# Scans kept out of the sort's first 24 steps, and a search's first level worked out by products

## What was changed

Steps 0 to 23 of the sort get no scans; the number for each element sorted in the later steps is worked out over those steps alone (still 5 in each turn, none in the last 32 steps). The search of the last edges has one level of fetches less. The last keys of all 1,600 rows are loaded in the setup and compared with the nodes, and the number of rows below each node is summed by 26 products on TensorE; GpSimd fetches the keys from the start of the sort's stage, and VectorE counts them after step 30 in place of step 65. The tables for it, which the later search after the sort also uses, are made in the setup.

```diff
-SEARCH_ROWS, SEARCH_KEYS, QUIET = 35, 65, 32
+SEARCH_KEYS, EARLY, QUIET = 30, 24, 32
 SR, SC = 64, E // 64
-KR, KC, KT = 1600, 125, 40
+KR, KC, KL = 1600, 125, 13
...
             def _(sp):
                 marks.load(sp)
                 ends.load(sp)
-                ends.store(sp)
...
             @block.gpsimd
             def _(pool):
+                ends.tables.make()
...
             @block.vector
             def _(dve):
+                ends.blank_rows()
...
                 marks.compare(dve)
-                ends.count_blocks(dve)
-                marks.weigh(dve)
+                ends.split_rows(dve)
+                marks.weigh(dve, lambda: ends.keep_rows(dve, p_rows[:, :]))
 
             @block.tensor
             def _(pe):
                 pe.wait_ge(made, 5)
+                ends.sum_rows(pe, p_rows[:, :])
                 marks.turn(pe)
...
     busy = len(steps) - QUIET
-    turns = sum(1 for what in steps[:busy] if what[0] == "turn")
-    work = sum(sum(ops_of(what)) for what in steps[:busy] if what[0] != "turn")
+    turns = sum(1 for what in steps[EARLY:busy] if what[0] == "turn")
+    work = sum(sum(ops_of(what)) for what in steps[EARLY:busy] if what[0] != "turn")
     rate, credit, at, out = (SCANS - (IN_TURN + 1) * turns) / work, 0.0, 0, []
 
     def take(k):
...
         return range(at - k, at)
 
     for i, what in enumerate(steps):
-        if i >= busy:
+        if i < EARLY:
+            out.append([])
+        elif i >= busy:
             out.append([take(SCANS)])
         elif what[0] == "turn":
             out.append([take(at % 2), take(IN_TURN)])
...
                 ends.clear()
-                firsts.make()
...
-                ends.fetch_rows(pool)
                 ends.fetch_keys(pool)
...
-                    if i == SEARCH_ROWS:
-                        ends.count_rows(dve)
                     if i == SEARCH_KEYS:
                         ends.count_keys(dve)
...
-    def weigh(self, dve):
+    def weigh(self, dve, beside):
...
         nc.vector.memset(self.cscan[:, 0:1], 0.0).then_inc(self.walls, 1)
+        beside()
         dve.wait_ge(self.cturn, 1)
...
+class NodeTables:
+
+
+    def __init__(self, nc, sb, sem, c):
+        self.nc = nc
+        self.bounds, self.places = sb(c, "bounds", [P, P], I32), sb(c, "places", [P, NJ], I32)
+        self.one = sb(c, "one", [P, NJ], BF16)
+        self.made = sem(c, "tables_made")
+
+    def make(self):
+
+        nc = self.nc
+        nc.gpsimd.iota(self.bounds[:, :], pattern=[[NJ, P]], base=0, channel_multiplier=0).then_inc(self.made, 1)
+        nc.gpsimd.iota(self.places[:, :], pattern=[[1, NJ]], base=NJ * (P - 1), channel_multiplier=0).then_inc(self.made, 1)
+        nc.gpsimd.memset(self.one[:, :], 1.0).then_inc(self.made, 1)
...
     def load(self, sp):
-        flat = self.key.rearrange("e o -> (e o)")
-        block_last = flat.rearrange("(q s) -> q s", s=KT * KC)[:, KT * KC - 1:KT * KC].rearrange("q o -> o q")
-        with self.nc.allow_non_contiguous_dma(reason="the last key of each block"):
-            sp.dma_start(self.top[:, 0:KT], block_last.to_broadcast((P, KT))).then_inc(self.tops_in, 16)
-            sp.dma_start(self.low[:, :], flat.rearrange("(q r s) -> q r s", r=KT, s=KC)[:, :, KC - 1]).then_inc(self.lows, 16)
-
-    def store(self, sp):
-        sp.wait_ge(self.lows, 16)
-        sp.dma_start(self.rowlast, self.low[:, :]).then_inc(self.lows, 16)
-        sp.wait_ge(self.lows, 32)
+
+        rows = self.key.rearrange("e o -> (e o)").rearrange("(r s) -> r s", s=KC)[:, KC - 1]
+        full = KR // KL
+        sp.wait_ge(self.blanked, 1)
+        with self.nc.allow_non_contiguous_dma(reason="the last key of each row"):
+            sp.dma_start(self.last[0:full, :], rows[0:full * KL].rearrange("(p r) -> p r", r=KL)).then_inc(self.lows, 16)
+            sp.dma_start(self.last[full:full + 1, 0:KR - full * KL], rows[full * KL:KR].rearrange("(p r) -> p r", p=1)).then_inc(self.lows, 16)
+
+    def blank_rows(self):
+
+        self.nc.vector.memset(self.last[:, :], NONE).then_inc(self.blanked, 1)
+
+    def split_rows(self, dve):
+
+
+        nc, wide, within = self.nc, (P, KL, P), (P, KL, NJ)
+        dve.wait_ge(self.lows, 32)
+        dve.wait_ge(self.tables.made, 3)
+        self.link(dve, 1, nc.vector.tensor_scalar(self.lastf[:, :], self.last[:, :], -1.0, None, ALU.add))
+        nc.vector.tensor_tensor(self.over[:, :, :], self.tables.bounds[:, :].unsqueeze(1).to_broadcast(wide), self.lastf[:, :].unsqueeze(2).to_broadcast(wide),
+                                ALU.is_gt).then_inc(self.split_up, 1)
+        dve.wait_ge(self.split_up, 1)
+        nc.vector.tensor_tensor(self.at[:, :, 0:P - 1], self.over[:, :, 1:P], self.over[:, :, 0:P - 1], ALU.subtract).then_inc(self.split_up, 1)
+        nc.vector.tensor_scalar(self.at[:, :, P - 1:P], self.over[:, :, P - 1:P], -1.0, 1.0, ALU.mult, ALU.add).then_inc(self.split_up, 1)
+        self.link(dve, 2, nc.vector.tensor_reduce(self.above[:, :], self.over[:, :, :], AX.X, ALU.add))
+        self.link(dve, 3, nc.vector.scalar_tensor_tensor(out=self.low[:, :], in0=self.above[:, :], scalar=float(NJ), in1=self.lastf[:, :], op0=ALU.mult, op1=ALU.add))
+        nc.vector.tensor_tensor(self.below[:, :, :], self.tables.places[:, :].unsqueeze(1).to_broadcast(within), self.low[:, :].unsqueeze(2).to_broadcast(within),
+                                ALU.is_gt).then_inc(self.split_up, 1)
+
+    def sum_rows(self, pe, bank):
+
+        pe.wait_ge(self.split_up, 4)
+        for r in range(KL):
+            self.nc.tensor.matmul(bank, self.at[:, r, :], self.below[:, r, :], start=r == 0, stop=False)
+            mm = self.nc.tensor.matmul(bank, self.over[:, r, :], self.tables.one[:, :], start=False, stop=r == KL - 1)
+        mm.then_inc(self.rows_summed, 1)
+
+    def keep_rows(self, dve, bank):
+
+        dve.wait_ge(self.rows_summed, 1)
+        self.link(dve, 4, self.nc.vector.tensor_copy(self.row[:, :], bank))
+        self.link(dve, 5, self.nc.vector.tensor_copy(self.index2[:, :], bank))
 
     def clear(self):
 
-        self.nc.gpsimd.memset(self.rows1[:, :, :], NONE).then_inc(self.prefill, 1)
         self.nc.gpsimd.memset(self.rows2[:, :, :], NONE).then_inc(self.prefill, 1)
 
-    def fetch_rows(self, pool):
+    def fetch_keys(self, pool):
 
         nc = self.nc
-        pool.wait_ge(self.prefill, 2)
-        pool.wait_ge(self.lows, 32)
-        pool.wait_ge(self.v, 3)
-        for j in range(NJ):
-            nc.gpsimd.indirect_dma_start(self.rows1[:, j, :], None, self.rowlast, bass.IndirectOffsetOnAxis(ap=self.index1[:, j:j + 1], axis=0),
-                                         bounds_check=KT - 1, oob_is_err=False).then_inc(self.rows_in, 16)
-
-    def fetch_keys(self, pool):
-
-        nc = self.nc
-        pool.wait_ge(self.v, 7)
+        pool.wait_ge(self.prefill, 1)
+        pool.wait_ge(self.v, 5)
         for j in range(NJ):
...
-    def count_blocks(self, dve):
-        nc = self.nc
-        dve.wait_ge(self.tops_in, 16)
-        self.link(dve, 1, nc.vector.tensor_tensor(self.hits[:, :, 0:KT], self.top[:, 0:KT].unsqueeze(1).to_broadcast((P, NJ, KT)), self.node(KT), ALU.is_le))
-        self.link(dve, 2, nc.vector.tensor_reduce(self.below1[:, :], self.hits[:, :, 0:KT], AX.X, ALU.add))
-        self.link(dve, 3, nc.vector.tensor_copy(self.index1[:, :], self.below1[:, :]))
-
-    def count_rows(self, dve):
-        nc = self.nc
-        dve.wait_ge(self.rows_in, 16 * NJ)
-        self.link(dve, 4, nc.vector.tensor_tensor(self.hits[:, :, 0:KT], self.rows1[:, :, :], self.node(KT), ALU.is_le))
-        self.link(dve, 5, nc.vector.tensor_reduce(self.below2[:, :], self.hits[:, :, 0:KT], AX.X, ALU.add))
-        self.link(dve, 6, nc.vector.scalar_tensor_tensor(out=self.row[:, :], in0=self.below1[:, :], scalar=float(KT), in1=self.below2[:, :],
-                                                         op0=ALU.mult, op1=ALU.add))
-        self.link(dve, 7, nc.vector.tensor_copy(self.index2[:, :], self.row[:, :]))
 
     def count_keys(self, dve):
```

More of the change, by code:

```diff
@@ L205, in build @@
         srcs, dsts = srcs_all[0:E, :], dsts_all[0:E, :]
-        rowlast = dram("rowlast", [KT, KT], I32)
         marks = dram("marks", [2, 2, 2, H], BF16)
@@ L236, in build @@
             sums_in = [sem(outer, f"sums_in{u}") for u in range(len(UNITS))]
-            firsts = Firsts(nc, sb, sem, outer, srcs_all, order[1], nid)
+            tables = NodeTables(nc, sb, sem, outer)
+            firsts = Firsts(nc, sb, sem, outer, srcs_all, order[1], nid, tables)
             blank = Blank(nc, sb, sem, outer, start2)
@@ L243, in build @@
                 flip = sb(c, "flip", [P, LOW + 1])
-                ends = Ends(nc, sb, ps, sem, c, dst, order[0], nid, rowlast, G)
+                ends = Ends(nc, sb, ps, sem, c, dst, order[0], nid, tables, G)
                 with Stage(nc) as cc:
@@ L345, in setup @@
         zerop = sb(c, "zerop", [P, P])
+        p_rows = ps(c, "p_rows", [P, NJ])
```

(57 more changed lines are left out.)

## The computation

```python
def _L1_gnn_ref(x, edge_index, edge_attr, u, batch, W1, b1, W2, b2, gamma, beta):
    col = edge_index[1]
    agg_sum = jax.ops.segment_sum(edge_attr, col, num_segments=n)
    agg_max = jax.ops.segment_max(edge_attr, col, num_segments=n)
    cnt = jax.ops.segment_sum(jnp.ones((edge_attr.shape[0], 1), edge_attr.dtype), col, num_segments=n)
...
def _L2_gnn_ref(node_emb, edge_index, W1, b1, W2, b2, Wg, bg):
    src, dst = (edge_index[0], edge_index[1])
    pair_emb = jnp.concatenate([node_emb[src], node_emb[dst]], axis=-1)
    h = jax.nn.relu(pair_emb @ W1 + b1)
    interaction = h @ W2 + b2
    gate = jax.nn.sigmoid(interaction @ Wg + bg)
    summed = jax.ops.segment_sum(interaction * gate, src, num_segments=N)
...
```

## The kernel as it stood

| What | us |
|---|---|
| median of the three runs | 5413.79 (5413.43 to 5415.61) |
| the profiled execution | 5415.88 |
| its span | 5414.2 |
| VectorE busy in the span | 3629.8 |
| TensorE busy in the span | 3324.8 |
| GpSimd busy in the span | 3505.2 |
| the setup stage ends, the sort's stage begins | 46 |
| the last scan ends | 887 |

### One profiled run, no edit

One profiled execution on the slowest core, in us unless ns is written; L12 is line 12 of the kernel. 1 busy time (PEld: TensorE's weight loads), 2 busy tenths in 40 slices (PEclk: granted clock), 3 DMA queues, 4 the chain that ended last, 5 costly groups with the idle time before them and its releaser, 6 DMA issues. The chain is left out here.

```text
span 5414.2 us, 55319 instructions
## 1 busy us (share of the span) xinstructions
PE 3324.8 (61%) x11850; PEld 1965.9 (36%) x11850; DVE 3629.8 (67%) x4317; ACT 1746.8 (32%) x3331; POOL 3505.2 (65%) x3608
## 2 busy tenths in 40 slices
PE   5889999445555555555555543666766666666761
PEld 3555555232323333333333321343433333343430
DVE  8999998743333333333333353888888888888886
ACT  2444445331111121111111111444444444444441
POOL 5424002557777777777777767777777777777763
PEclk9866667667777777777776755777777777777775
DMA  8967763574444444444444423444444444444431
GB/s 183 240 218 239 233 198 122 199 129 115 117 121 115 121 115 120 116 120 116 119 121 115 113 53 68 103 106 103 104 104 104 103 105 102 103 105 104 103 89 31
DMA packets 1002230, 676.25 MB, mean 125 GB/s; under 512 B 647698, under 2 KB 806728, under 8 KB 1001665
## 3 DMA queue, kind: packets, MB, share of 16 engines
q1 hardware_dynamic: 728128, 343.93, 25.3%
q0 software_dynamic: 114592, 119.79, 12.6%
q10 hardware_dynamic: 159390, 211.24, 10.9%
HBM read 342.43 MB, written 332.14 MB: 125 GB/s over the span
## 5 line engine op out<-in xcount | busy, mean ns | idle before, releaser
L1847 POOL DMA_INDIRECT got<-tabg,ix x1568 | 1479.3, 943 | 488.0 <-issue 477.6
L2040 POOL DMA_INDIRECT got<-tabg,ix x1568 | 1479.3, 943 | 477.8 <-issue 477.8
L179 PE MATMUL p_got<-ident,got 128*128 128x128 f32 (+1 forms) x784 | 207.5, 416 | 908.4 <-DMA got<-tabg,ix 908.4
L1961 DVE TENSOR_TENSOR pre<-own,p_got 128x512 f32<-128x512 f32 x196 | 134.5, 686 | 876.7 <-PE p_got L179 855.9
L186 PE MATMUL p_out<-ident,run 128*128 128x128 f32 (+1 forms) x3136 | 698.0, 361 | 5.6 <-DVE run L2225 3.5
L186 PEld LDWEIGHTS p_out<-ident,run 128*128 128x128 f32 (+1 forms) x3136 | 541.9, 215 | 322.6 <-issue 315.4
L2073 PE MATMUL p_got<-ident,got 128*128 128x128 f32 (+1 forms) x784 | 177.7, 367 | 645.4 <-DMA got<-tabg,ix 645.4
L1914 ACT ACTIVATE hid<-pre,B 128x512 f32<-128x512 f32 x196 | 141.2, 720 | 1273.0 <-DVE pre L1961 1268.0
L643 DVE TENSOR_TENSOR_SCAN run<-p_mk,run,feat 128x512 f32<-128x512 f32 x390 | 495.0, 1278 | 64.8 <-PE p_mk L754 64.5
L179 PEld LDWEIGHTS p_got<-ident,got 128*128 128x128 f32 (+1 forms) x784 | 132.4, 207 | 956.8 <-DMA got<-tabg,ix 956.8
L1945 DVE TENSOR_TENSOR_SCAN own<-mk,own,p_first 128x512 f32<-128x512 bf16 x195 | 248.8, 1276 | 299.0 <-PE p_first L179 299.0
(11 more groups left out here) (386 smaller groups left out, 6672.4 us busy)
## 6 DMA issues: line engine op xcount, KB each, us to landing
t<-rows ACTq DMA_DIRECT2D x195, 512.0 KB
first<-start SPq DMA_DIRECT2D x390, 256.0 KB
t<-rows ACTq DMA_DIRECT2D x195, 288.0 KB
got<-tabg,ix POOLq DMA_INDIRECT x3136
start<-zeros SPq DMA_DIRECT2D x100, 500.0 KB
ea<-in_ea_dram SPq DMA_DIRECT2D x390, 128.0 KB
mk<-marks SPq DMA_DIRECT2D x780, 64.0 KB, 2.6
start<-zeros SPq DMA_DIRECT2D x195, 256.0 KB
```

Of the source, the lines that this page charges most:

```text
L179: mm = nc.tensor.transpose(by_place(bank, g)[:, :, cc], by_edges[0:g.p, cc, :, :].rearrange("p h f -> p (h f)"), ident[0:g.p, 0:g.p])
L1847: nc.gpsimd.indirect_dma_start(got[s][0:g.p, cc, h, :], None, tabg, bass.IndirectOffsetOnAxis(ap=ix[0:g.p, g.n, h, cc:cc + 1], axis=0)).th ...
L2040: nc.gpsimd.indirect_dma_start(got[s][0:g.p, cc, h, :], None, tabg, bass.IndirectOffsetOnAxis(ap=ix[0:g.p, g.n, h, cc:cc + 1], axis=0)).th ...
```

## A guess before measuring

VectorE was taken to set the time where the change acts, with TensorE close behind. The sum 5413.8 + 10 - 4.8 - 2 + 1.6 + 4 gave about 5422 us, range 5397 to 5449.

## On the chip

The edit hardly moved the run time (+0.44%).

The changed kernel takes 5439.30 us, the kernel before 5413.61 us, medians of 8 runs each on the same chips (5422.87 to 5444.44 and 5406.99 to 5416.21). The ratio is 1.0044, 95% interval [1.0033, 1.0055]: slower by 24 us, by the medians 26. Its runs are spread over 22 us, those of before over 9. The profiled execution of after took 5430.03 us with a span of 5428.3, which is 14.1 us over the span of before. That run lies 9 us under its kernel's median, so the traces show 14 of the 24 to 26 us.

A forecast was written before the change was run, and what follows sets the result against it.

The forecast's parts named there:

- no change within 0.2%: Whole kernel: about 5422 us, counted as the same as before; chance 0.40, against 0.22 for faster and 0.38 for slower.
- TensorE's pace: Sort at the low clock: VectorE asks for scans each 1.96 us, TensorE gives one each 2.02; net 10 us lost.
- a count that goes: Inside the sort: the second count, comparison and reduction 2.2 us each, is removed from VectorE; 4.8 us gained.
- the first scan's wait: Sort on VectorE: the wait of the first scan is removed; about 2 us gained.
- the setup: Before the sort: the row splitting takes 1.6 us more than the block count it replaces.
- waiting for the gathers: Sort, by step 30: 49 gathers take 98 us against about 85 available, so VectorE may wait; 4 us lost.
- 64.5 us of waiting for TensorE: Scans in the sort before the change: they already wait this long for TensorE, nearly all of it in turns.
- The full clock may last further into the sort: Sort: TensorE starts later, so full clock may last longer, set against low-clock losses of some 14 us; net 10 lost.
- the lockout of 30 us: Scan-free sort steps: unbroken sort operations lock out GpSimd's gathers, VectorE stands still some 30 us at step 30; 5450 us.
- slower (0.38): Whole kernel: the case that the changed kernel is slower than the kernel before; chance 0.38.

## Looking back

### Why the prediction was right about the range and too low in its sum

The prediction expected about 5422 us, no change within 0.2%. Its sum was 10 us lost to TensorE's pace, 4.8 gained by a count that goes, 2 by the first scan's wait, 1.6 lost in the setup and 4 in waiting for the gathers. The changed kernel took 5439.3 us and the kernel before 5413.6.

**The main cause of the measured loss.** Two loads of the source indices, each about 25,000 packets of 16 bytes, stand in the same queue as the loads of the edge features and block it for 17 to 20 us. Four buffers of groups let six or seven more scans start before they are empty. Before the change these scans were spread between sort operations, one each 2.2 us, and lasted 15 us in the first case and 20 in the second, where a 4.9 us count ran as well; the scans stood still for 7.6 and 2.5 us. With the scans started at step 24, the first block falls into the turns at step 30, where scans follow one another without sort work: the buffers are empty after 11 us and the standstill is 13.0 us; the second block also meets a turn, and the count is gone: 7.0 us. Of the second increase, 4.5 us, the missing count makes about half: with scans beside all steps and the count gone that standstill was 5.0 us. With the index loads moved to the end of the stage, the changed kernel went from 25.7 us behind the kernel before to 3.4 us ahead of it (5407.8 against 5411.2), a gain of 29.1, and the kernel before gained 10.8 us by the same edit (5400.3). So about 18 of the 26 us hang on the index loads (29.1 less 10.8), or 15 of 24 by the ratios. The traces show 10 of these directly as longer standstills. The other 5 to 8 are not resolved, nor are the 7.4 us that are left between the two kernels without these loads.

**Which part of the change did it.** The schedule alone, put into the kernel before, took 5429.6 us against 5411.2, a loss of 18.4 us. The search by products with scans beside all steps took 5414.5 us, a difference within the noise. Most of the loss is the schedule's; the 4 us by which the two parts together fall short of 25.7 are not assigned.

**The step that failed: the sum has no term for loads that a later start of the scans pushes into the turns.** The prediction took the scans' 64.5 us of waiting for TensorE as lying nearly all in turns, and let it stand. In fact 10.1 us of it were two waits of 7.6 and 2.5 us that TensorE passed on, itself waiting for a DMA. A wait "for TensorE" was not followed back to its own cause. The term would have been +10 us by the traces; with it the same sum gives 5432, slower, nearer the 5439.3 measured. Even that nearness would be luck in part, since the sum's 10 us for TensorE's pace and 4 us for the gathers were not shown either.

**TensorE's pace at the lower clock, "a net 10 us lost".** The prediction let VectorE ask for a scan each 1.96 us where TensorE gives one each 2.02. Not shown as a cause. The even pace of 1.96 us that the prediction worked out never occurs: scans are dealt out whole, so most still start 2.11 us apart and about every fifth is a pair, which TensorE takes without a wait. With the same dense scans and the index loads out of the way, the scans waited 47.6 and 61.6 us for TensorE in two traces that differ only in a memset's start; the kernel before, with its index loads moved too, had 54.1. In the traces with the index loads in place, the waits other than the two standstills were 59.5 us after and 54.3 before. The term lies inside the spread of 14 us, so it is not excluded either; the 7.4 us left between the two kernels could be such a cost.

**"The full clock may last further into the sort".** Wrong. The granted clock was 1.00 until 210 us before, and only until 160 us after, although TensorE started its work 50 us later.

**The count removed (4.8 us), the first scan's wait (2.5), the setup (1.4 measured, 1.6 predicted).** Right in size, as the traces show each.

**VectorE waiting for the gathers, 4 us, and the lockout of 30 us as the way to slower.** The prediction feared that GpSimd's gathers would not get through beside unbroken sort operations. Neither wait came in the changed kernel. With the index loads moved and GpSimd's memset held back, VectorE waited 1.4 us for the last gather. The 49 gathers took 83 us instead of 98, since between unbroken sort operations one gets through each 1.6 us (1.33 plus 0.30), where beside scans it had been one in 2.2. The strongest way to slower was named wrongly; it was the index loads.

**Not in the sum either.** The conversion of the keys took 5.0 us instead of 1.5, because GpSimd's memset now starts before it. It is real in the trace; with the index loads moved and the memset held back, the conversion took 0.96 us, but the time stayed at 5407.9 us, against 5407.8 with the memset in place; a gain under 5 us is hidden by the noise. The scan-free steps cost 0.17 us more at each boundary, 3.6 us.

**Range and chances.** 5439.3 lies in 5397 to 5449. The likeliest case given, no change within 0.2% (0.40), did not come; slower (0.38) did, by 24 us. That the time lies inside the range does not bear out the mechanism: the upper end came from the lockout, which did not occur.

### What to carry to other kernels

When work beside a fixed order of steps is moved, list the transfers that are issued by count of that work, and see which steps they now meet: a load that blocked a queue for 17 us cost 2.5 us beside a count, and one that blocked it for 20 us cost 13 us in front of a turn. Follow a wait for an engine back to what that engine waited for before pricing it as that engine's pace. Loads of many 16-byte pieces belong where nothing waits in the same queue behind them; here that gained 10.8 us in the kernel before and 26 to 29 in the changed one.

### What the runs showed of the hardware

A memset of GpSimd and an operation of VectorE can exclude each other, and the one that starts first wins. After the change the memset starts at 47.51 us and the conversion, started at 48.60, ends at 53.6; before, the conversion started at 47.25 and took 1.52 us, and the memset behind it 6.09 us instead of 5.21. With no memset beside it the conversion took 0.96 us (timeline of GpSimd, after):

```profile
47.51 5.21 POOL L1024 MEMSET rows<- 128x6125 int32 x1 [44.63 <-POOLq L69]
```

The conversion meanwhile (timeline of VectorE, after):

```profile
48.60 5.03 DVE L650 TENSOR_SCALAR ka<-si 128x1664 int32<-128x1664 int32 x1
```

The Trainium skill, "SBUF — State Buffer", Who interferes with whom, says that the shared ports are an exclusive lock and that the issue order decides who blocks; the trace agrees with 5.03 us against 1.52.

The sort's operations on VectorE go with slower gathers on GpSimd (timelines of GpSimd and VectorE). A gather took 1.00 us while VectorE stood still or ran scans back to back (after, 131 to 138 us), 1.87 beside scans and pairs of 416-element sort operations in turn (before, 63 to 88 us), and mostly 1.33 in unbroken chains of these operations (after, 60 to 101 us).

The granted clock fell from full to half in a stretch without a pause of TensorE before the change, and in a stretch where it had nothing to do after (windows of 10 us of before; the columns are named in the first line):

```profile
core 0: us, PE busy (x) PEld busy (x) DVE busy (x) ACT busy (x) POOL busy (x), PEclk, DMA share, GB/s
...
200.00:210.00 10.00, 8.43 (x52) 5.88 (x50) 9.33 (x9) 6.86 (x14) 0.00 (x0) 1.00 0.89 291
210.00:220.00 10.00, 8.22 (x28) 5.02 (x28) 9.97 (x9) 3.65 (x7) 0.00 (x0) 0.51 1.23 173
```

The same windows' view of after:

```profile
150.00:160.00 10.00, 6.23 (x39) 4.55 (x37) 8.12 (x3) 5.17 (x11) 0.00 (x0) 1.00 0.92 286
160.00:170.00 10.00, 0.00 (x0) 0.00 (x0) 9.81 (x7) 0.00 (x0) 0.75 (x2) 0.53 0.05 17
```

Full is 2.4 GHz and half 1.2. The second case has TensorE idle from 156.2 to 170.3 us, around the 13 us in which VectorE counts the keys; the first has it busy for 8.2 to 8.4 of 10 us on both sides of the fall.

The time of the changed kernel also varies more: 5422.9 to 5444.4 us, against 5407.0 to 5416.2 for the kernel before, and 5398.3 to 5401.6 for that kernel with its index loads moved. With them moved, the changed kernel still ranges from 5403.0 to 5416.6. No run here shows why.
